# Products for later stages in other gaps of six attentions, and a first self-attention projected ahead of its root

## The chip, the cores and the metric

The kernel runs on 8 NeuronCores of one Trainium2 chip. Each core computes 2 of 16 sequences of 64 tokens with 128 features, and nothing passes between cores. The metric is the device time of the slowest core, in microseconds (us); a profiled execution gives, beside it, the span of each core from its first to its last instruction.

## The reference

Four layers in a row, each with an attention of 16 heads of 8 features in fp32. `ctx` is a second input of the same shape.

```
x  -> LN, self-attention sa0 (rotary, causal) + x
   -> LN, cross-attention ca0 to ctx (rotary) + x  -> LN, gelu MLP ff0 (512 hidden) + x
   -> LN, cross-attention ca1 to LN(ctx) + x       -> silu MLP ff1 (no norm) + x
   -> scores x.w; the 10 best tokens of a sequence take cross-attention ca2 to ctx instead of x
   -> LN, self-attention sa3 + x  -> LN, cross-attention ca3 to LN(ctx) + x
   -> LN, mixture of 8 experts, best 2 of each token, gates by softmax + x
LN(x) = (x - mean) / sqrt(var + 1e-5) * g + b
rotary(z) = z * cos + partner(z) * sin, where partner swaps the halves of each head
```

## The kernel before, in words

The program is written out by hand for five engines: TensorE (PE), VectorE (DVE), ScalarE (ACT), GpSimd (POOL) and the DMA queues of SyncE (SP) and ScalarE. Each runs its list in program order; semaphores alone order one against another, so the order on an engine is the order of the text. Activations lie transposed: 128 features on the partitions, 128 tokens (2 sequences of 64) along the row.

A layer norm takes: a product with `centre` (identity minus mean) into `ps_centred`; ScalarE's square; on TensorE a sum over partitions in two products into `ps_variance`, of which the first adds epsilon (`variance`: lines 834 and 839); ScalarE's logarithm and exponential, which leave 1/sqrt in `root` (`take_root`, lines 412 and 414). `sa0` then makes `feat` on VectorE (`features`, lines 599 and 601) and projects keys, queries (each with a copy whose halves are swapped, `turned_weight`) and values from it. Two operations with bias and table, and a sum, apply the rotary angles (`rope_biased`, lines 604 to 606).

`attention(name)` is the same for all six. `score` (line 873) writes four banks of `ps_s`, sequence by sequence. VectorE takes row maxima (line 615) and subtracts them for banks 0, 2 and 3 (line 621), ScalarE for bank 1 (line 443). TensorE turns each bank in a pair of transposes (line 961), ScalarE takes the exponential (line 451), TensorE sums denominators and outputs (line 970), VectorE takes reciprocals (line 645) and multiplies (line 653), and `join_heads` projects the result into the stream (lines 824 to 828) after `open_join` has put the old stream plus biases into `ps_centred` (line 817). In front of each pair of transposes, `between(name, at)` with `at` = 0 to 3 places products that later stages need: biases carried through weights (`fold_bias`, one column, line 892), weights with gains or with `centre` multiplied in (`fold_gain`, `fold_output`, lines 879 and 883), keys and values of the next cross-attention (line 851 for values). VectorE copies them (`copy_folds`, lines 629 and 632), ScalarE places values (`place_values`, line 426). `keep_warm` issues small products on zeros (line 803), whose results nobody reads. GpSimd multiplies gains, turns weights, adds biases to the stream (line 335) and spreads keys over slots (line 344).

The wait that holds the mask and the rotary step of `sa0` behind `late_sb`, in the list of VectorE:

```python
            features("sa0", 1)
            dve.wait_ge(ident_made, 1)
            dve.wait_ge(late_loaded, 16)
            v.tensor_copy(ident16[:, :], ident[:, :])
            v.tensor_copy(causal16[:, :], table("causal")).then_inc(mask_made, 1)
```

## Time and profile before

| | us |
|---|---|
| runs of the kernel, median of 3 | 91.6 (90.94 to 91.74) |
| the profiled execution, slowest core's device time | 90.39 |
| its span, core 1 | 88.2 |
| spans of all cores | 87.5 to 88.2 |

The span runs from the first to the last instruction of a core; the device time holds what lies around it too. Rows of a timeline read: start, duration, engine, line, operation, output and inputs, shape, how often; a bracket at the end tells how long the engine stood idle ahead of it and what released it. Several instructions of one kind are merged into one row, whose duration goes from the start of the first to the end of the last. An fp32 product counts as two matmul instructions (x2). Starts of successive rows on one engine give the time that each takes from the engine; durations hold latency as well.

### The profile page before, as it was taken

The numbers are of one execution on the slowest core, as the hardware profiler recorded it, in microseconds if no ns is written. First come the engines' busy times: TensorE is split into PE (matmuls) and PEld (weight loads), VectorE is DVE, ScalarE is ACT, GpSimd is POOL, SyncE is SP. The second block draws the span as 40 slices with busy tenths as digits, with TensorE's granted clock in tenths as the row PEclk, the third lists the DMA queues.
The fourth block names the chain that finished last, engine by engine and source line by source line (L and its number), as shares of the span: only waits on it lengthen the run. The fifth ranks groups of instructions, "written<-read, shape, count | busy, mean of one in ns | idle before, by whom it ended". The sixth has DMA issues, their size and how long they took to land.

```text
span 88.2 us, 2485 instructions; the slowest of 8 cores (87.5 to 88.2 us)
## 1 busy us (share of the span) xinstructions
PE 78.4 (89%) x1006; PEld 62.0 (70%) x1006; DVE 43.2 (49%) x148; ACT 47.7 (54%) x145; POOL 19.9 (23%) x39
## 2 busy tenths in 40 slices
PE   6997799788999998989879797999899899999980
PEld 4557568565789983758648573777467699998980
DVE  2014697646673336561397549863765255211220
ACT  0540656431736961796757232913361888885750
POOL 3270635870007037007003920002000000000000
PEclk9999999999999999999999999999999999999999
DMA  0889999999997100000000000000000000000001
GB/s 21 142 237 306 310 261 296 286 313 364 312 357 305 59 7 0 0 7 0 0 0 0 7 0 0 0 7 0 0 0 7 0 0 0 0 0 7 0 0 33
DMA packets 2907, 8.04 MB, mean 91 GB/s; under 512 B 712, under 2 KB 1616, under 8 KB 2640
## 3 DMA queue, kind: packets, MB, share of 16 engines
q1 hardware_dynamic: 2464, 7.66, 28.2%
q10 hardware_dynamic: 432, 0.23, 0.9%
q8 instruction: 8, 0.13, 0.6%
q14 instruction: 3, 0.02, 0.1%
HBM read 7.82 MB, written 0.07 MB: 89 GB/s over the span
## 4 chain that ended last, share of the span: by engine, by line
PE 63%; DVE 17%; DMA 7%; ACT 3%; issue 3%; POOL 2%; SPq 1%; DVEq 0%
PE ps_s L1119 8%; PE ps_s L961 8%; DMA late_sb<-in_late 7%; PE ps_s L970 6%; DVE row_max L615 5%; PE ps_k L1129 4%; PE ps_q L1129 4%; PE ps_s L873 3%; PE ps_k L839 2%; PE ps_s L861 2%; PE ps_x L817 2%; PE ps_x L826 2%; DVE shifted L621 2%; DVE rden L645 2%; PE ps_q L842 2%
## 5 line engine op out<-in xcount | busy, mean ns | idle before, releaser
L552 ACT ACTIVATE hid_e<-ps_s,moe_cols_sb 128x128 f32<-128x128 f32 x32 | 11.4, 367 | 3.0 <-PE ps_s L1119 1.0
L1119 PE MATMUL ps_s<-feat,moe_sb 128*128 128x128 f32 x64 | 12.0, 277 | 0.3 <-DVE feat L601 0.3
L961 PE MATMUL ps_s<-ident,shifted 128*128 128x128 f32 x48 | 9.3, 292 | 2.3 <-DVE shifted L621 2.1
L443 ACT ACTIVATE shifted<-ps_s,row_max 128x64 f32<-128x64 f32 x24 | 5.6, 315 | 9.8 <-DVE row_max L615 9.8
L615 DVE TENSOR_REDUCE row_max<-ps_s 128x4 f32<-128x256 f32 x24 | 9.0, 416 | 3.2 <-PE ps_s L873 3.2
L451 ACT ACTIVATE probs_t<-ps_s 128x256 f32<-128x256 f32 x24 | 8.7, 386 | 3.0 <-PE ps_s L961 3.0
L1119 PEld LDWEIGHTS ps_s<-feat,moe_sb 128*128 128x128 f32 x64 | 9.5, 192 | 0.6 <-DVE feat L601 0.6
L405 ACT ACT_TABLE_LOAD x6 | 7.7, 1283 | 2.2 <-issue 2.1
L645 DVE RECIPROCAL rden<-ps_s 128x64 f32<-128x64 f32 x11 | 6.1, 558 | 4.5 <-PE ps_s L970 4.4
L961 PEld LDWEIGHTS ps_s<-ident,shifted 128*128 128x128 f32 x48 | 5.2, 144 | 4.3 <-DVE shifted L621 3.1
L873 PE MATMUL ps_s<-keys,queries 32*64 32x256 f32 x96 | 6.5, 384 | 1.3 <-DVE queries L606 0.5
L803 PE MATMUL ps_s<-zeros 128*32 128x256 bf16 x37 | 6.4, 328 | 0.9 <-POOL zeros L314 0.9
L621 DVE TENSOR_TENSOR shifted<-ps_s,row_max 128x256 f32<-128x256 f32 x18 | 6.9, 413 | 0.0
L418 ACT ACTIVATE squares<-ps_x 128x128 f32<-128x128 f32 x6 | 1.7, 278 | 9.1 <-PE ps_x L826 8.0
L1129 PE MATMUL ps_q<-moe_sb,hid_e 128*128 128x128 f32 x32 | 6.3, 278 | 0.0
L1129 PE MATMUL ps_k<-moe_sb,hid_e 128*128 128x128 f32 x32 | 5.9, 280 | 0.0
L873 PEld LDWEIGHTS ps_s<-keys,queries 32*64 32x64 f32 x96 | 3.4, 131 | 3.4 <-ACT keys L475 0.8
L335 POOL TENSOR_SCALAR stream_next<-stream,cols_sb 128x128 f32<-128x128 f32 x3 | 1.8, 606 | 16.7 <-DVE stream L577 16.7
L803 PEld LDWEIGHTS ps_s<-zeros 128*32 128x32 bf16 x37 | 3.7, 112 | 2.3 <-POOL zeros L314 0.9
L970 PE MATMUL ps_s<-probs_t,late_sb 128*32 128x64 f32 x192 | 5.2, 225 | 0.0
L970 PE MATMUL ps_s<-probs_t,values 128*32 128x64 f32 x192 | 4.9, 219 | 0.0
L1129 PEld LDWEIGHTS ps_q<-moe_sb,hid_e 128*128 128x128 f32 x32 | 4.9, 192 | 0.0
(214 smaller groups left out, 149.9 us busy)
## 6 DMA issues: line engine op xcount, KB each, us to landing
moe_sb<-in_moe_w SPq DMA_DIRECT2D x2, 2048.0 KB
w_sb<-in_weights SPq DMA_DIRECT2D x4, 320.0 KB, 10.0
mlp_sb<-in_mlp_w SPq DMA_DIRECT2D x2, 512.0 KB, 9.1
w2t_sb<-in_w2t SPq DMA_DIRECT2D x1, 256.0 KB, 6.2
w_sb<-in_weights SPq DMA_DIRECT2D x1, 256.0 KB, 8.6
w_sb<-in_weights SPq DMA_DIRECT2D x1, 192.0 KB, 5.1
late_sb<-in_late SPq DMA_DIRECT2D x1, 152.0 KB, 6.0
w_sb<-in_weights ACTq DMA_DIRECT2D x1, 128.0 KB, 3.0
```

What stands on the lines that cost most here:

```text
L405: nc.scalar.preload_act_table_set(name)
L451: nc.scalar.activation(probs_t[:, b], both, ACT.Exp, scale=SCALE).then_inc(probs_ready, 1)
L552: nc.scalar.activation(hid_e[:, e % 2, c, :], ps_s[:, c, 0:P], ACT.Gelu, bias=moe_cols_sb[:, i:i + 1]).then_inc(expert_active, 1)
L615: v.tensor_reduce(row_max[:, b], scores[b % STRIPS], AX_X, ALU.max, negate=(b == ACT_BANK)).then_inc(row_max_ready, 1)
L621: v.tensor_tensor(shifted[:, b].rearrange("p (t k) -> p t k", t=SLOTS), scores[b % STRIPS], most, ALU.subtract).then_inc(shift_done, 1)
L645: v.reciprocal(rden[:, s], ps_s[:, s * STRIPS, 0:SEQ]).then_inc(den_inverted, 1)
L803: mm(bank[0:BLOCK_F, WARM_N:2 * WARM_N], zeros16[:, :].broadcast_to([P, BLOCK_F]), zeros16[:, :].broadcast_to([P, WARM_N]), start=True, st ...
L873: ins = mm(ps_s[h * SEQ:(h + 1) * SEQ, s * STRIPS + g, 0:SLOTS * SEQ], queries[r, s], keys[r, a, s].rearrange("p t k -> p (t k)"), start=n ...
L961: ins = nc.tensor.transpose(ps_s[:, b, at:at + HALVES * SEQ], shifted[:, b, j * BLOCK:(j + 1) * BLOCK], ident[:, :])
L970: ins = mm(ps_s[k * BLOCK_F:(k + 1) * BLOCK_F, s * STRIPS + (what is not None), 0:SEQ], cells[:, h * HALF_F:h * HALF_F + BLOCK_F], probs_t ...
L1119: mm(ps_s[:, c, 0:P], moe1_sb[:, e, c * P:(c + 1) * P], feat[:, :], start=True, stop=True).then_inc(expert_hidden, 1)
L1129: ins = mm(ps_e[e % 2][:, 0:D], hid_e[:, e % 2, c, :], moe2_sb[:, e, c, :], start=(c == 0), stop=(c == CH - 1))
```

## The change

The first self-attention. A weight's product with x centred and multiplied by the gain is taken before 1/sqrt is known; the root is multiplied into the rotary angles instead (`rooted_angles`), and a reduction over four parts sums product and bias parts (`rope_first`, which replaces `rope_biased`). The bias parts come from four one-column products of the weights with the norm's bias, a VectorE addition, and four ScalarE activations that scale the angle tables. GpSimd makes `feat` for the values. The turned key weight moves from ScalarE to GpSimd. Twelve warm-ups at the start become eight, eight behind the variance become four, and two stand ahead of the bias products. The mask moves from `late` to `early`; `cols` and `early` change queues, and ca0's weights are issued ahead of `late`.

The variance sums of sa0, ca0 and ca1 are opened (`open_variance`) ahead of a wait and closed (`close_variance`) behind it. In `between`, products move from 1, 2 and 3 to 0 and 1, and a new place "last" stands behind the sums of sa0 and sa3. ca1's query bias is made with ff0's hidden biases. For ca3, the bias scores of the second sequence move behind the scores of the first. Copies move: two folds of sa0 and one of sa3 to ScalarE, values of sa3 to VectorE, one key addition of ca0 to GpSimd. Parts of the diff that rename semaphores, indices and columns are left out.

```diff
@@ -279,10 +285,10 @@
...
-            sp.dma_start(early_sb[:, :], early).then_inc(early_loaded, 16)
+            sp.dma_start(cols_sb[:, :], cols).then_inc(cols_loaded, 16)
...
+            sp.dma_start(w_sb[:, 5:10, :], weights[:, 5:10, :]).then_inc(w_loaded["ca0"], 16)
...
-            sp.dma_start(w_sb[:, 5:10, :], weights[:, 5:10, :]).then_inc(w_loaded["ca0"], 16)
@@ -316,9 +322,13 @@
...
+            pool.memset(zeros_first, 0.0).then_inc(zeros_made, 1)
...
-            pool.tensor_copy(as_halves(turned_weight("sa0", "q")), turned(weight("sa0", "q"))).then_inc(q_turned, 1)
-            pool.memset(values[:, :, :, :, :].rearrange("p a b t f -> p (a b t f)"), 0.0).then_inc(zeros_made, 1)
+            for which in "kq":
+                pool.tensor_copy(as_halves(turned_weight("sa0", which)), turned(weight("sa0", which))).then_inc(sa0_turned, 1)
+            pool.memset(zeros_last, 0.0).then_inc(zeros_made, 1)
@@ -337,15 +347,24 @@
...
+                    link(pool.tensor_tensor(rope_k[:, 2], rope_k[:, 0], rope_k[:, 1], ALU.add))
...
+            pool.wait_ge(first_copied, 1)
+            pool.wait_ge(root_ready, 1)
+            pool.tensor_tensor(feat_a[:, :], centred_sb[:, :], root[:, :], ALU.mult).then_inc(pool_feat_a, 1)
+            pool.wait_ge(pool_feat_a, 1)
+            pool.wait_ge(cols_loaded, 16)
+            pool.tensor_scalar(feat[:, :], feat_a[:, :], col("sa0", "b"), None, ALU.add).then_inc(feat_ready, 1)
@@ -458,28 +477,31 @@
...
-            nc.scalar.copy(as_halves(turned_weight("sa0", "k")), turned(weight("sa0", "k"))).then_inc(k_turned, 1)
...
+            act.wait_ge(first_biases, 1)
+            for parts, b in ((rope_k, "bk"), (rope_q, "bq")):
+                nc.scalar.activation(parts[:, 2], angles("cos"), ACT.Copy, scale=small("sa0", b))
+                nc.scalar.activation(parts[:, 3], angles("sin"), ACT.Copy, scale=small("sa0", b + "r")).then_inc(first_biases_roped, 1)
+            act.wait_ge(keys_roped, 1)
+            for t in range(ACT_SLOTS):
+                ins = nc.scalar.activation(keys[:, 0, :, t, :], rope_k[:, 4], ACT.Copy, scale=table("slot")[:, t:t + 1])
+            ins.then_inc(keys_act_spread, 1)
...
-            act.wait_ge(keys_roped, 1)
-            for t in range(ACT_SLOTS):
-                ins = nc.scalar.activation(keys[:, 0, :, t, :], rope_k[:, 2], ACT.Copy, scale=table("slot")[:, t:t + 1])
-            ins.then_inc(keys_act_spread, 1)
...
+            nc.scalar.activation(ctx_squares[:, :], ps_u[:, 0:P], ACT.Square).then_inc(ctx_squared, 1)
+            nc.scalar.copy(ctx_centred[:, :], ps_u[:, 0:P]).then_inc(ctx_centred_copied, 1)
...
-            nc.scalar.activation(ctx_squares[:, :], ps_u[:, 0:P], ACT.Square).then_inc(ctx_squared, 1)
-            exponentials("sa0", (0,))
-            nc.scalar.copy(ctx_centred[:, :], ps_u[:, 0:P]).then_inc(ctx_centred_copied, 1)
-            exponentials("sa0", (1, 2, 3))
+            exponentials("sa0", range(BANKS))
+            act.wait_ge(small_copied, 1)
+            nc.scalar.copy(folded_sb[:, 0, :], fold_a)
+            nc.scalar.copy(as_halves(folded_sb[:, 1, :]), turned(fold_a)).then_inc(folds_act_copied, 1)
@@ -529,9 +551,9 @@
...
-            exponentials("sa3", (0,))
-            place_values("sa3", ps_values)
-            exponentials("sa3", (1, 2, 3))
+            exponentials("sa3", range(BANKS))
+            act.wait_ge(small_copied, ATTNS.index("sa3") + 1)
+            nc.scalar.copy(woc_sb[:, 3, :], fold_b).then_inc(woc_act_copied, 1)
@@ -652,12 +672,29 @@
...
+            def place_values_sa3():
+                dve.wait_ge(v_projected, VALUED.index("sa3") + 1)
+                for e in range(EVENS):
+                    rows = slice(e * SEQ, (e + 1) * SEQ)
+                    ins = v.tensor_copy(values[rows, ATTNS.index("sa3"), :, 0:3:2, e * HD:(e + 1) * HD],
+                                        ps_values[rows, 0:P].rearrange("p (b h d) -> p b h d", h=HALVES, d=HD))
+                ins.then_inc(values_ready, 1)
+            def rope_first(n, ps, parts, dst):
+                v.tensor_tensor(parts[:, 0:2], ps.rearrange("p (t s q) -> p t s q", t=2, s=SEQS_CORE), rooted_angles[:, :, :, :], ALU.mult).then_inc(first_products, 1)
+                dve.wait_ge(first_products, n + 1)
+                dve.wait_ge(first_biases_roped, n + 1)
+                return v.tensor_reduce(dst, parts[:, 0:4].rearrange("p t s q -> p (s q) t"), AX_X, ALU.add)
...
+                dve.wait_ge(late_loaded, 16)
@@ -673,24 +710,33 @@
...
+            dve.wait_ge(ident_made, 1)
+            v.tensor_copy(ident16[:, :], ident[:, :])
...
-            features("sa0", 1)
-            dve.wait_ge(ident_made, 1)
-            dve.wait_ge(late_loaded, 16)
-            v.tensor_copy(ident16[:, :], ident[:, :])
+            dve.wait_ge(squared, 1)
+            v.tensor_scalar(centred_sb[:, :], ps_centred, col("sa0", "g"), None, ALU.mult).then_inc(first_copied, 1)
+            dve.wait_ge(early_loaded, 16)
...
-            dve.wait_ge(early_loaded, 16)
+            dve.wait_ge(first_smalls, 2)
+            first = COLS.index(("sa0", "sbk"))
+            v.tensor_tensor(small_sb[:, 0:4], ps_u[:, 0:4], cols_sb[:, first:first + 4], ALU.add).then_inc(first_biases, 1)
+            wait_root("sa0")
+            at, width = EARLY["cos"][0], 2 * SEQ
+            v.tensor_tensor(rooted_angles[:, :, :, :], early_sb[:, at:at + width].rearrange("p (t o q) -> p t o q", t=2, o=1).broadcast_to([P, 2, SEQS_CORE, SEQ]),
+                            root[:, :].rearrange("p (o s q) -> p o s q", o=1, s=SEQS_CORE).broadcast_to([P, 2, SEQS_CORE, SEQ]), ALU.mult).then_inc(angles_rooted, 1)
+            dve.wait_ge(angles_rooted, 1)
...
-            rope_biased("sa0", "k", ps_k[:, P:3 * P], rope_k, rope_k[:, 2]).then_inc(keys_roped, 1)
+            rope_first(0, ps_s[:, 0, 0:2 * P], rope_k, rope_k[:, 4].rearrange("p s q -> p (s q)")).then_inc(keys_roped, 1)
...
-            rope_biased("sa0", "q", ps_q, rope_q, queries[:, :, :]).then_inc(queries_ready, 1)
+            rope_first(1, ps_q[:, 0:2 * P], rope_q, queries[:, :, :].rearrange("p s q -> p (s q)")).then_inc(queries_ready, 1)
...
-            rope_biased("ca0", "k", ps_k[:, P:3 * P], rope_k, rope_k[:, 2]).then_inc(keys_roped, 1)
+            v.scalar_tensor_tensor(rope_k[:, 0], by_seq(ps_k[:, P:2 * P]), col("ca0", "bk"), angles("cos"), ALU.add, ALU.mult)
+            v.scalar_tensor_tensor(rope_k[:, 1], by_seq(ps_k[:, 2 * P:3 * P]), col("ca0", "bkr"), angles("sin"), ALU.add, ALU.mult).then_inc(keys_roped, 1)
@@ -808,6 +855,8 @@
...
+                if 3 in chunks:
+                    ins = mm(ps_biases[:, CH:CH + 1], weight("ca1", "q"), col("ca1", "b"), start=True, stop=True)
@@ -865,6 +921,8 @@
...
+                    if s == 1 and name == "ca3":
+                        bias_scores(name, (1,))
@@ -898,52 +956,51 @@
...
-                if name == "sa0" and at == 1:
                     pe.wait_ge(ca0_turned, 2)
                     fold_bias("ca0", "bqr", 1)
-                    pe.wait_ge(w_loaded["ca0"], 16)
+                if name == "sa0" and at == 1:
                     fold_bias("ca0", "bo", 2).then_inc(folds_made, 1)
                 if name == "sa0" and at == 2:
                     mm(ps_k[:, P:2 * P], weight("ca0", "k"), ctx_sb[:, :], start=True, stop=True)
                     mm(ps_k[:, 2 * P:3 * P], turned_weight("ca0", "k"), ctx_sb[:, :], start=True, stop=True).then_inc(k_projected, 1)
-                if name == "sa0" and at == 3:
+                if name == "sa0" and at == "last":
+                    pe.wait_ge(ctx_squared, 1)
                     pe.wait_ge(ctx_centred_copied, 1)
-                    pe.wait_ge(ctx_squared, 1)
                     mm(ps_u[:, 2 * P:3 * P], mean_of[:, :], ctx_squares[:, :], start=True, stop=True).then_inc(ctx_variance_ready, 1)
                     project_values("ca0", ctx_sb, ps_q[:, 3 * P:4 * P])
+                    pe.wait_ge(folds_act_copied, 1)
                 if name == "ca0" and at == 0:
-                    fold_output("ca0", fold_b)
-                    fold_bias("ca1", "bq", 0).then_inc(folds_made, 1)
+                    fold_output("ca0", fold_b).then_inc(folds_made, 1)
+                    pe.wait_ge(w_loaded["ca1"], 16)
+                    pe.wait_ge(ctx1_ready, 1)
+                    project_values("ca1", ctx1_feat, ps_values)
                 if name == "ca0" and at == 1:
-                    pe.wait_ge(ctx1_ready, 1)
                     mm(ps_keys, weight("ca1", "k"), ctx1_feat[:, :], start=True, stop=True).then_inc(k_projected, 1)
-                if name == "ca0" and at == 2:
-                    project_values("ca1", ctx1_feat, ps_values)
                 if name == "ca1" and at == 0:
                     pe.wait_ge(w_loaded["ca2"], 16)
                     fold_bias("ca2", "bo", 0).then_inc(folds_made, 1)
+                    project_values("ca2", ctx_sb, ps_values)
                 if name == "ca1" and at == 1:
                     mm(ps_keys, weight("ca2", "k"), ctx_sb[:, :], start=True, stop=True).then_inc(k_projected, 1)
-                if name == "ca1" and at == 2:
-                    project_values("ca2", ctx_sb, ps_values)
                 if name == "ca2" and at == 0:
                     pe.wait_ge(tokens_copied, 1)
                     fold_output("ca2", fold_b)
-                if name == "ca2" and at == 1:
                     fold_bias("sa3", "bq", 0)
                     fold_bias("sa3", "bk", 1)
+                if name == "ca2" and at == 1:
+                    fold_bias("sa3", "bo", 2).then_inc(folds_made, 1)
+                if name == "ca2" and at == 2:
                     pe.wait_ge(diag_made, 1)
                     mm(ps_u[:, P:2 * P], mean_of[:, :], chosen_diag[:, :], start=True, stop=True).then_inc(chosen_spread, 1)
-                if name == "ca2" and at == 2:
-                    fold_bias("sa3", "bo", 2).then_inc(folds_made, 1)
                 if name == "sa3" and at == 0:
                     pe.wait_ge(feat_ready, 3)
                     project_values("sa3", feat, ps_values)
+                    fold_output("sa3", fold_b)
+                    fold_bias("ca3", "bq", 0)
                 if name == "sa3" and at == 1:
-                    fold_output("sa3", fold_b)
-                if name == "sa3" and at == 2:
-                    fold_bias("ca3", "bq", 0)
                     fold_bias("ca3", "bo", 1).then_inc(folds_made, 1)
+                if name == "sa3" and at == "last":
+                    pe.wait_ge(woc_act_copied, 2)
@@ -960,10 +1017,15 @@
...
-                pe.wait_ge(values_ready, VALUED.index(name) + 1)
+                if name != "sa3":
+                    pe.wait_ge(values_ready, VALUED.index(name) + 1)
+                if name == "sa0":
+                    pe.wait_ge(late_loaded, 16)
...
+                        if name == "sa3" and what is not None:
+                            pe.wait_ge(values_ready, VALUED.index(name) + 1)
@@ -971,6 +1033,7 @@
...
+                between(name, "last")
@@ -992,42 +1055,52 @@
...
+            open_variance()
...
-            variance("sa0")
+            close_variance("sa0")
+            keep_warm(WARM["first biases"], ps_s[:, 3])
+            pe.wait_ge(cols_loaded, 16)
...
+            mm(ps_u[:, 0:1], weight("sa0", "k"), col("sa0", "b"), start=True, stop=True)
+            mm(ps_u[:, 2:3], weight("sa0", "q"), col("sa0", "b"), start=True, stop=True).then_inc(first_smalls, 1)
+            pe.wait_ge(sa0_turned, 2)
+            mm(ps_u[:, 1:2], turned_weight("sa0", "k"), col("sa0", "b"), start=True, stop=True)
+            mm(ps_u[:, 3:4], turned_weight("sa0", "q"), col("sa0", "b"), start=True, stop=True).then_inc(first_smalls, 1)
+            pe.wait_ge(first_copied, 1)
+            mm(ps_s[:, 0, 0:P], weight("sa0", "k"), centred_sb[:, :], start=True, stop=True)
+            mm(ps_s[:, 0, P:2 * P], turned_weight("sa0", "k"), centred_sb[:, :], start=True, stop=True).then_inc(k_projected, 1)
+            project_queries(weight("sa0", "q"), centred_sb[:, :], turned_weight("sa0", "q"))
...
-            pe.wait_ge(feat_ready, 1)
-            mm(ps_k[:, P:2 * P], weight("sa0", "k"), feat[:, :], start=True, stop=True)
-            pe.wait_ge(k_turned, 1)
-            mm(ps_k[:, 2 * P:3 * P], turned_weight("sa0", "k"), feat[:, :], start=True, stop=True).then_inc(k_projected, 1)
-            pe.wait_ge(q_turned, 1)
-            project_queries(weight("sa0", "q"), feat[:, :], turned_weight("sa0", "q"))
...
-            fold_output("sa0", fold_b)
-            fold_bias("sa0", "bo", 0).then_inc(small0_made, 1)
...
+            pe.wait_ge(first_biases, 1)
...
-            project_values("sa0", feat, ps_u[:, P:2 * P])
...
+            pe.wait_ge(first_products, 1)
...
+            pe.wait_ge(feat_ready, 1)
+            project_values("sa0", feat, ps_u[:, P:2 * P])
+            fold_output("sa0", fold_b)
+            fold_bias("sa0", "bo", 0).then_inc(small0_made, 1)
...
+            open_variance()
...
-            variance("ca0")
+            close_variance("ca0")
@@ -1044,6 +1117,8 @@
...
+            pe.wait_ge(biases_ready, 2)
+            open_variance()
@@ -1105,7 +1180,7 @@
...
-            bias_scores("ca3")
+            bias_scores("ca3", (0,))
...
```

## Rows read from the trace of the kernel before

**Rows 1.** The page: its head, the granted clock, the chain by engine.

```profile
span 88.2 us, 2485 instructions; the slowest of 8 cores (87.5 to 88.2 us)
...
PEclk9999999999999999999999999999999999999999
...
PE 63%; DVE 17%; DMA 7%; ACT 3%; issue 3%; POOL 2%; SPq 1%; DVEq 0%
```

**Rows 2.** The view of all cores: span and mean granted clock.

```profile
core 3: 87.5 us, clock 1.000
...
core 6: 88.1 us, clock 1.000
```

**Rows 3.** Timeline of TensorE from 0.5 to 11 us: core 3, then core 6.

```profile
5.30 1.06 PE L803 MATMUL ps_s<-zeros 128*32 128x256 bf16 x8
...
9.74 1.09 PE L873 MATMUL ps_s<-keys,queries 32*64 32x256 f32 x16
...
5.97 1.45 PE L803 MATMUL ps_s<-zeros 128*32 128x256 bf16 x8
...
10.41 0.88 PE L873 MATMUL ps_s<-keys,queries 32*64 32x256 f32 x12
```

**Rows 4.** Timeline of core 1, all engines, 0 to 12.5 us: start, duration, engine.

```profile
5.22 0.39 PE L839 MATMUL ps_k<-squares,mean_of 128*128 128x128 f32 x2
...
5.95 0.31 ACT L414 ACTIVATE root<-logs 128x128 f32<-128x128 f32 x1
...
8.20 0.23 DVE L681 CAST ident<-ident 128x128 bf16<-128x128 f32 x1 [1.15 <-DMA late_sb<-in_late]
...
9.41 0.69 ACT L475 ACTIVATE keys<-rope_k,early_sb 128x128 f32<-128x128 f32 x2 [0.21 <-DVE rope_k L606]
...
9.93 0.36 DVE L606 TENSOR_TENSOR queries<-rope_q 128x128 f32<-128x128 f32 x1
```

**Rows 5.** The page, costliest groups: busy, mean ns of one, idle before.

```profile
L615 DVE TENSOR_REDUCE row_max<-ps_s 128x4 f32<-128x256 f32 x24 | 9.0, 416 | 3.2 <-PE ps_s L873 3.2
...
L621 DVE TENSOR_TENSOR shifted<-ps_s,row_max 128x256 f32<-128x256 f32 x18 | 6.9, 413 | 0.0
```

**Rows 6.** Timelines of TensorE, VectorE, ScalarE of core 1, 10 to 27 us.

```profile
10.43 1.09 PE L873 MATMUL ps_s<-keys,queries 32*64 32x256 f32 x16 [0.52 <-DVE queries L606]
...
12.90 0.42 PE L961 MATMUL ps_s<-ident,shifted 128*128 128x128 f32 x2
...
13.83 0.39 PE L912 MATMUL ps_u<-ctx_squares,mean_of 128*128 128x128 f32 x2
...
14.53 0.44 PE L961 MATMUL ps_s<-ident,shifted 128*128 128x128 f32 x2
...
16.02 0.49 PE L817 MATMUL ps_x<-stream_next,centre 128*128 128x128 f32 x2
16.96 0.46 PE L824 MATMUL ps_u<-heads_out,w_sb 128*128 128x128 f32 x2 [0.46 <-DVE heads_out L653]
...
12.79 0.74 DVE L621 TENSOR_TENSOR shifted<-ps_s,row_max 128x256 f32<-128x256 f32 x2
...
11.91 0.93 ACT L443 ACTIVATE shifted<-ps_s,row_max 128x64 f32<-128x64 f32 x4 [1.39 <-DVE row_max L615]
```

**Rows 7.** Timelines of core 1, later stages: five rows of TensorE, one of VectorE.

```profile
22.96 0.45 PE L851 MATMUL ps_k<-w_sb,ctx_feat 128*64 128x64 f32 x8
...
31.69 0.39 PE L834 MATMUL ps_k<-eps_col,mean_of 128*128 128x128 f32 x2
31.92 0.39 PE L839 MATMUL ps_k<-squares,mean_of 128*128 128x128 f32 x2
...
46.22 0.50 PE L892 MATMUL ps_x<-cols_sb,w_sb 128*128 128x1 f32 x4
...
55.28 0.44 PE L961 MATMUL ps_s<-ident,shifted 128*128 128x128 f32 x2 [0.41 <-DVE shifted L621]
...
61.25 0.29 DVE L754 TENSOR_TENSOR queries<-ps_q,root 128x128 f32<-128x128 f32 x1 [0.78 <-ACT root L414]
```

More of the change, by code:

```diff
@@ L98 @@
 LATE_N = _at
-WARM = {"start": 12, "first square": 2, "first root": 8}
+WARM = {"start": 8, "first square": 2, "first biases": 2, "first root": 4}
 WARM_HEADS = {"sa0": 0, "ca0": 0, "ca1": 4, "ca2": 0, "sa3": 2, "ca3": 2}
@@ L1060, in _ @@
             pe.wait_ge(keys_pool_spread, 3)
-            bias_scores("ca1")
+            bias_scores("ca1", range(SEQS_CORE))
             pe.wait_ge(queries_ready, 3)
```

85 lines of the change are left out of this document (47 added, 38 removed).

## The prediction

> **What bounds the kernel now.** The page comes first [rows 1]: the chain that ended last is 63% TensorE, 17% VectorE and 7% a wait for a DMA. TensorE's share is not arithmetic alone: it runs its products in program order, and whatever stands in front of the product that the chain needs is paid in full. The view of the cores is second [rows 2]: spans lie between 87.5 and 88.2 us. Third, the start of single cores [rows 3]: core 3 issues its first scores at 9.74 and core 6 at 10.41; taken from their spans (87.5, 88.1) that leaves 77.8 and 77.7. Core 1, the slowest, starts them at 10.43 [rows 6] of 88.2. So everything behind the first scores takes the same 77.7 us on each, and the start of the slowest core can be priced by itself. Last come the timelines, of the start [rows 4] and of the attentions [rows 6, 7], in which the reader looks for what the transposes (four pairs in each attention, T0 to T3) wait for.
>
> **The start.** Before, on core 1, the variance product starts at 5.22 and the root ends at 6.26; features and projections follow; VectorE stands until 8.20 for late_sb, which holds the mask, and queries end at 10.29 [rows 4]. Core 6 starts as late for another reason: eight warm-ups that take 1.06 on core 3 take 1.45 there [rows 3]. The granted-clock line is at full throughout [rows 1], so I read the two levels (1.2 and 2.4 GHz) from this pace; the rise falls at another moment on each core.
>
> Now: four fewer warm-ups ahead of x give at most the tenths by which x landed earlier, and I count none. The opening of the variance sum, one 128x128 product, leaves the path; before, it stood at 31.69 and its successor at 31.92 [rows 7] in a later stage, so 0.23 is its price: root at 6.0. Projections don't wait for the root; they use the centred x times its gain. Instead the path holds, behind the variance product, two warm-ups (2 x 0.13, from eight in 1.06 [rows 3]) and four one-column bias products. Two such with their latency take 0.50 [rows 7], so I take 0.2 each, 0.8; with the end of the variance product's slot they are through near 6.6 on core 1. VectorE adds the biases (0.15, an estimate for its smallest operation) and multiplies the angles by the root, 256 elements like the shift's 0.413 [rows 5]: 7.2. Then each rope has one product of 256 elements and one reduction of 512. Bounds of the reduction: 0.416, the row for 256 elements, and 0.83, twice that [rows 5]; I take 0.75, near the upper end, as elements are most of it. Both ropes need 2 x (0.41 + 0.75) less a little overlap, 2.2, against 2.1 for the casts and six operations between 8.20 and 10.29 [rows 4]. Queries come near 9.4 and scores at 9.55 on a core whose clock rises as on core 1. On a core like 6 bias products and some projections run at the lower level, 0.4 more: 9.95. The slowest of eight counts: 10.43 - 9.95, about **0.45**; bounds 0 and 1.2 (all cores rise as core 3 did).
>
> Reduction of 256 elements and product of 256 elements cost the same here, 0.416 and 0.413 [rows 5]. The Trainium skill, "VectorE: DVE Perf Modes", section "Rules for kernel authors", speaks against putting a reduction on a hot path: it calls it the slowest operation and advises to restructure. The rows agree on the rate but not on a penalty; by rate alone it is my 0.75, and a reduction slower per element than a product would make the first rival below.
>
> What hides the rest: ScalarE's four bias scalings (two of this size take 0.69 [rows 4], so 1.4) run beside VectorE's angles and products, each just ahead of its reduction. GpSimd turns both weights before the bias products need them, with a part of the clearing of values on either side, and makes the features, now for values alone, which TensorE reaches only behind projections, context product and masks. On the queues, cols and early_sb change places and ca0's 320 KB go ahead of late_sb. late_sb is now first read by the first denominators, beyond 13; behind less it had landed by 8.20 [rows 4], so some 5 us cover the move; uncovered, it would stall every sum. early_sb, 32 KB larger, would cost one for one if it landed after about 6.6.
>
> **First attention.** T1 starts at 12.90 because ScalarE's shift ends at 11.91 + 0.93 = 12.84; the bias product that leaves the place ahead of T1 gains nothing. T3 starts at 14.53, behind the context variance (13.83) and the values. VectorE's last shift ends at 12.79 + 0.74 = 13.53 [rows 6]. With both products put behind the sums, T3 starts at 13.83: 0.70, of which two successive exponentials give back 0.06. Late next: join_heads also waits for the context root. From variance product to end of root takes 6.26 - 5.22 = 1.04 [rows 4]; TensorE is through its sums at 16.02 - 0.64 = 15.4, the root is there at 16.4 and the join at 16.5, against 16.96 before [rows 6]. Gain **0.46**, not 0.64. The values of ca0 lie beside that wait; ScalarE's two fold copies lie between last exponential and context root. VectorE loses these copies and the key addition, which GpSimd takes over ahead of its spreading; GpSimd does keys before roped biases now, and TensorE needs both only at bias_scores, over a microsecond behind the join.
>
> **Later stages.** ca0's variance sum is opened before the stream arrives: 0.23 less in front of its root, **0.22** with queries as late. ca0: the values of ca1 (22.96, 0.45 with latency [rows 7]) stood in front of T2; now they lie beside the row maxima. 0.38 of issue less the 0.06 above: **0.32**. ca1 has the same: **0.32**. The third hidden-bias product (0.2) is covered by the table load that ScalarE makes ahead of gelu; without that cover it costs its 0.2. ca1's variance opening (31.69 [rows 7]) goes: 0.23, but its squares become late next: **0.15**. ca2: two bias products (46.22, 0.50 [rows 7]) leave the place ahead of T1, but the join needs GpSimd's chain too, which begins with the small biases: between 0 and 0.4; **0.15**, as the chosen-token product comes later in exchange. sa3: fold and bias leave the places ahead of T1 and T2, and placing values leaves ScalarE for VectorE, which does it beside the exponentials: between 0 and ca0's 0.32; **0.18**, since TensorE's stand of 0.41 ahead of T0 at 55.28 [rows 7] must now hold both products. ca3: half of the bias scores move behind the first scores, so queries (61.25 + 0.29 = 61.54 [rows 7]) become the limit instead of TensorE: **0.13**. The experts are untouched.
>
> **Sum.** 0.45 + 0.46 + 0.22 + 0.32 + 0.32 + 0.15 + 0.15 + 0.18 + 0.13 = 2.38, of which 1.93 behind the first scores. The profiled execution took 90.39 (span 88.2 and 2.2 around it), so it would take 88.0. The median of the shown runs is 91.6, 1.2 higher; I put the difference on it: 91.6 - 2.4 = **89.2**.
>
> **Rivals.** The start gives nothing: bias products, angles and 512-element reductions replace root and features one for one. For it: the ropes are no shorter, 2.2 against 2.1. Against it: the wait for late_sb goes on core 1. Time 91.6 - 1.93 = 89.7.
>
> The gaps overflow: what moved ahead of T0 delays T0. For it: the 0.41 ahead of sa3's T0 is as long as what comes into it. Against it: a late T0 costs nothing while T1 waits for ScalarE's shift. If T0 slips in three attentions and T3's gain halves there, 0.45 is lost, and with the ca2 and sa3 terms 0.8: 90.0.
>
> The clock rises late. Four warm-ups are gone, TensorE may stand idle ahead of x, and one-column products are light work. For it: eight warm-ups already differ by 0.4 between cores [rows 3]. A later rise on the slowest core doubles projections, context and masks (0.9 + 0.2 + 0.5); with 1.0 of that open, the start is 0.5 worse instead of 0.45 better: 90.2. The other side is the same mechanism held longer: variance product and warm-ups through at 5.8, then twice 3.1 (bias products 0.8, projections 0.9, context 0.2, masks 0.5, values 0.4, folds 0.3) puts scores at 12.0, 1.6 late, and doubled scores, transposes and sums of the first attention add 1.3: 2.9 - 1.93 = 1.0 slower, **92.6**. It decides where the lower level lasts beyond about 12 us on any core.
> The Trainium skill, "TensorE: Matmul & The Clock Gate", section "Part 1: The HAM clock gate (the "warmup" mystery)", says that recent activity releases the clock and that the moment varies from run to run. The two paces in rows 3 agree that it varies; by that rule fewer warm-ups make this rival, by the rows TensorE is hardly less busy than before.
>
> **How the numbers follow.** Forecast 0.50; start gives nothing 0.22; overflow 0.13; late rise 0.10; low through the first attention 0.05. The predicted time is 89.2. The range reaches 90.7, where a late rise meets a part of the overflow, and down to 88.2, where the start gains 1.2 and later terms reach their upper bounds; left out are the slower rival and the outer parts of the others. A measurement of this kernel tells 1% (0.9 us) from no change: below 90.7 lie the first three and most of the fourth, less what two of them together would cost: faster 0.85, same 0.10, slower 0.05.
>
> **What would show it.** Right: first scores of the slowest core near 9.95 and 75.8 behind them; no wait for late_sb; T3 close behind T2 in the first four attentions; at the first join a wait for the context root. Wrong: T0 behind a fold rather than VectorE's shift; bias products or projections at the slower pace beyond 7; a reduction over 0.83; ScalarE's first shift late by more than a tenth because keys, folds and copies are queued ahead of it.

## The result, and the profile after

| | before | changed |
|---|---|---|
| median of 20 runs each, same chip | 90.54 us (90.28 to 95.19) | 94.55 us (91.55 to 99.31) |
| profiled execution, span of the slowest core | 90.39, 88.2 | 94.54, 92.4 |

The kernel became slower. The ratio is 1.0144, 95% interval 1.0106 to 1.0181; ratios leave out runs in which cores lie far apart, and since here those late cores are the kernel's own (14 of 20 runs, 94.47 to 95.11 us; a fifteenth, 99.31, shows a lower granted clock besides), the medians above, over all runs, say more. The forecast was 89.2, counted from the 91.6 of three runs; as a difference it was 2.4 faster, and measured is 4.0 slower (94.55 - 90.54).

The page after: its head, the granted clock, the chain by engine.

```profile
span 92.4 us, 2498 instructions; the slowest of 8 cores (86.4 to 92.4 us)
...
PEclk9999999999999999999999999999999999999999
...
PE 76%; DVE 11%; ACT 4%; issue 4%; POOL 2%; DVEq 0%; POOLq 0%
```

TensorE's share of the chain went from 63% [rows 1] to 76%, and the wait for a DMA (7%) is gone. The view of the cores shows what the head only hints at.

```profile
core 2: 86.4 us, clock 1.000
core 3: 90.0 us, clock 1.000
core 4: 92.4 us, clock 0.998
...
core 7: 86.4 us, clock 1.000
```

Before, the spans lay within 0.7 us [rows 2]; now two cores are faster than any was, and six are later by 1 to 4 us. So the same program has two starts. TensorE of core 4, the slowest:

```profile
3.85 0.61 PE L850 MATMUL ps_s<-zeros 128*32 128x256 bf16 x2
...
5.65 0.59 PE L1067 MATMUL ps_u<-cols_sb,w_sb 128*128 128x1 f32 x2
6.10 0.57 PE L1068 MATMUL ps_u<-cols_sb,w_sb 128*128 128x1 f32 x2
...
9.37 1.04 PE L850 MATMUL ps_s<-zeros 128*32 128x256 bf16 x4
...
13.48 1.98 PE L931 MATMUL ps_s<-keys,queries 32*64 32x256 f32 x16
...
18.75 1.06 PE L1018 MATMUL ps_s<-ident,shifted 128*128 128x128 f32 x4
```

And of core 7, which is level with core 4 up to 4.4 us (the rows go on through three attentions, for the steps below):

```profile
5.03 0.39 PE L850 MATMUL ps_s<-zeros 128*32 128x256 bf16 x2
5.35 0.38 PE L1067 MATMUL ps_u<-cols_sb,w_sb 128*128 128x1 f32 x2
5.60 0.36 PE L1068 MATMUL ps_u<-cols_sb,w_sb 128*128 128x1 f32 x2
...
7.33 0.62 PE L850 MATMUL ps_s<-zeros 128*32 128x256 bf16 x4
...
10.11 1.09 PE L931 MATMUL ps_s<-keys,queries 32*64 32x256 f32 x16 [0.38 <-DVE queries L694]
...
13.29 0.60 PE L1018 MATMUL ps_s<-ident,shifted 128*128 128x128 f32 x4
...
16.29 0.49 PE L873 MATMUL ps_u<-heads_out,w_sb 128*128 128x128 f32 x2
...
19.31 1.09 PE L931 MATMUL ps_s<-keys,queries 32*64 32x256 f32 x16
...
24.82 0.49 PE L875 MATMUL ps_x<-heads_out,woc_sb 128*128 128x128 f32 x2
...
27.27 0.36 PE L859 MATMUL ps_k<-cols_sb,w_sb 128*128 128x1 f32 x2
...
28.68 0.39 PE L881 MATMUL ps_k<-eps_col,mean_of 128*128 128x128 f32 x2
28.91 1.05 PE L1125 MATMUL ps_x<-hid,w2c_sb 128*128 128x128 f32 x8
...
30.70 0.47 PE L889 MATMUL ps_k<-squares,mean_of 128*128 128x128 f32 x2
...
32.27 1.09 PE L931 MATMUL ps_s<-keys,queries 32*64 32x256 f32 x16
```

Read the distance between starts: a bias product takes 0.42 to 0.45 on core 4 and 0.22 to 0.25 on core 7, four warm-ups 0.96 against 0.55; the first scores last 1.98 against 1.09. Core 4 is at the lower of the two levels (1.2 and 2.4 GHz) to beyond 19 us, though TensorE has no idle time in any of its rows from 0.88 to there; core 7 rose at about 4.9, and the five late cores beside core 4 rose between 12.2 and 13.4. The granted-clock line reads full on both and is no help. First scores start at 13.07 to 13.80 on the six late cores and at 10.21 and 10.11 on cores 2 and 7; before, at 9.74 to 10.43 [rows 3, 6]. Behind the scores the early cores take 76.3 us (86.4 - 10.1), 1.4 less than the 77.7 of before, and so does late core 0 (89.3 - 13.13 = 76.2), whose clock rose just ahead of them; core 4, which rose later, takes 78.9.

### The profile page after: what moved, and what is told of

Same layout as the page of the kernel before. It is cut to its first block, busy times and chain, and to the rows that moved or that the text cites. A ratio compares the mean times of both kernels' runs of the same rounds, so it can differ in the third digit from the quotient of the medians.

```text
span 92.4 us, 2498 instructions; the slowest of 8 cores (86.4 to 92.4 us)
## 1 busy us (share of the span) xinstructions
PE 86.0 (93%) x1008; PEld 67.5 (73%) x1008; DVE 45.5 (49%) x144; ACT 49.5 (54%) x149; POOL 21.5 (23%) x44
## 4 chain that ended last, share of the span: by engine, by line
PE 76%; DVE 11%; ACT 4%; issue 4%; POOL 2%; DVEq 0%; POOLq 0%
PE ps_s L1194 8%; PE ps_s L1018 8%; PE ps_s L1032 6%; PE ps_s L931 5%; PE ps_s L850 4%; PE ps_k L1204 4%; PE ps_q L1204 4%; DVE row_max L632 3%; PE ps_k L889 3%; PE ps_x L866 3%; PE ps_x L875 2%; PE ps_k L881 2%; ACT shifted L462 2%; PE ps_q L898 2%; PE ps_u L877 2%
## 5 line engine op out<-in xcount | busy, mean ns | idle before, releaser
L574 ACT ACTIVATE hid_e<-ps_s,moe_cols_sb 128x128 f32<-128x128 f32 x32 | 11.4, 368 | 3.0 <-PE ps_s L1194 1.0
L1018 PE MATMUL ps_s<-ident,shifted 128*128 128x128 f32 x48 | 10.3, 322 | 0.7 <-DVE shifted L638 0.3
L931 PE MATMUL ps_s<-keys,queries 32*64 32x256 f32 x96 | 7.6, 429 | 0.9 <-ACT queries L552 0.4
L1018 PEld LDWEIGHTS ps_s<-ident,shifted 128*128 128x128 f32 x48 | 5.8, 161 | 3.2 <-DVE shifted L638 1.2
L599 DVE TENSOR_TENSOR stream<-ps_u,stream_next 128x128 f32<-128x128 f32 x8 | 2.3, 289 | 5.5 <-PE ps_u L1148 2.3
```

The lines of the kernel that those rows point to most:

```text
L574: nc.scalar.activation(hid_e[:, e % 2, c, :], ps_s[:, c, 0:P], ACT.Gelu, bias=moe_cols_sb[:, i:i + 1]).then_inc(expert_active, 1)
L931: ins = mm(ps_s[h * SEQ:(h + 1) * SEQ, s * STRIPS + g, 0:SLOTS * SEQ], queries[r, s], keys[r, a, s].rearrange("p t k -> p (t k)"), start=n ...
L1018: ins = nc.tensor.transpose(ps_s[:, b, at:at + HALVES * SEQ], shifted[:, b, j * BLOCK:(j + 1) * BLOCK], ident[:, :])
```

## The experiments

Twelve kernels in four sets; each set ran on one chip beside the kernel before, whose median there stands in the table. The table has medians of all runs, the range of core spans over them, and first scores by core in the profiled execution.

| | us | before | core spans | first scores |
|---|---|---|---|---|
| e1_start12 | 92.35 | 91.51 | 86.5 to 90.3 | 10.2 to 11.3, one 13.95 |
| e3_wide_biases | 90.87 | 91.51 | 86.1 to 89.2 | 9.9 to 12.6 |
| e4_old_start | 91.62 | 91.51 | 85.9 to 89.9 | 9.7 to 11.3 |
| e5_before_start8 | 91.43 | 91.51 | 87.6 to 90.3 | 10.4 to 11.4 |
| e6_wide_start12 | 90.97 | 91.20 | 86.5 to 88.9 | 10.2 to 11.4, one 12.60 |
| e7_light_behind | 95.57 | 91.20 | 87.1 to 93.7 | 12.6 to 14.1 |
| e8_before_light | 95.86 | 91.20 | 89.8 to 93.7 | 12.0 to 13.5 |
| e9_wide_adds | 90.92 | 91.20 | 86.2 to 88.9 | 10.6 to 11.0, one 12.50 |
| e10_dense_gaps | 90.11 | 90.99 | 86.5 to 89.6 | 10.8 to 11.5 |
| e11_open_first | 91.28 | 90.99 | 86.6 to 89.4 | 10.8 to 11.5, two 13.0 |
| e12_dense_thin | 89.89 | 90.95 | 86.4 to 87.9 | 10.2 to 11.6 |
| e13_old_start_dense | 90.19 | 90.95 | 85.8 to 88.2 | 9.8 to 11.6 |

The theory: the changed start gives TensorE thinner work (four warm-ups fewer, one-column products) while its clock is still low, and the rise comes late. The rival: the new start is longer by its own steps, and the clock is incidental. Cores 2 and 7 of the changed kernel already speak against it, for the same steps put their scores at 10.21 and 10.11, as early as before.

**Warm-ups or one-column products.** One edit each on the changed kernel:

```diff
-WARM = {"start": 8, ...
+WARM = {"start": 12, ...                                   # e1_start12
-mm(ps_u[:, 0:1], weight("sa0", "k"), col("sa0", "b"), ...  # and three more
+mm(ps_u[:, 0:P], weight("sa0", "k"), col("sa0", "b").broadcast_to([P, P]), ...  # e3_wide_biases
```

> The changed kernel with twelve warm-ups ahead of x again instead of eight. Theory A (the four missing warm-ups let TensorE's clock rise late): all cores issue first scores by about 10.6, spans 86.5 to 87.3, time 88.8 to 89.8. Theory B (the light one-column bias products behind the variance product keep the clock down): most cores stay late as in the changed kernel, spans up to 92.4, time 92 to 94.6. Theory C, the rival (the new start is longer by its own steps and the clock is incidental): the paces differ less, but the time stays above 91.

> The changed kernel with the four one-column bias products widened to 128 equal columns; same order, same slots at full clock (0.22 each). Theory B: with dense products in that place the clock rises on all cores as in the kernel before, first scores by 10.6, time 88.8 to 90. Theory A: nothing changes, several cores start scores beyond 13, time 92 to 94.6. Theory C: time as changed, above 91.5.

Each took away most of the lateness, neither all. With twelve warm-ups seven cores of the profiled execution rose early (scores by 11.3) and one not. Over its four runs 9 of 32 cores end at 90.1 to 90.3, the rest by 87.5, and the median is still above that of the kernel before. With wide products (128 equal columns, of which one is read) every core rose by about 10 and none was left at the lower level in its scores: 0.9927 (0.9898 to 0.9955) of the time before. Widening costs TensorE nothing even at the lower level: in the pair shown below, the second projection behind the four products starts at 8.80 with wide and at 8.81 with thin ones.

**The kernel before with fewer warm-ups; its start with the new attentions.** The second takes the order of products, loads and rotary steps up to the first scores, and the warm-ups, from the kernel before, and all else from the changed one.

```diff
-WARM = {"start": 12, "first square": 2, "first root": 8}
+WARM = {"start": 8, "first square": 2, "first root": 8}   # e5_before_start8
```

> The kernel before with eight warm-ups ahead of x instead of twelve, nothing else. Theory A: the clock rises late on several cores, first scores beyond 11 there, time 92 or more. Theory B and C: eight warm-ups behind the variance and full products follow, so the rise comes as before or slightly later, time 90.2 to 91.0.

> The start of the kernel before (features, projections, twelve and eight warm-ups, late_sb ahead of ca0's weights) with the moved products of the attentions and the opened variances of the change. All theories: first scores at 9.7 to 10.5 as before; behind them 76.2 to 76.4, as on the two cores of the changed kernel whose clock rose early (86.4 less 10.1 and 10.2), instead of 77.7. Time 89.0 to 89.4, ratio to before 0.983 to 0.988. If the moved products gain only where the start changes too: 90.5.

Twelve warm-ups made eight in the old kernel cost no time that the runs can tell: 1.0026 (0.9987 to 1.0066). So the missing warm-ups alone don't explain the result. The old start with the new attentions confirmed the 76.2 to 76.3 us behind the scores (best run 89.71), but its other three runs had one to three cores at 88.8 to 89.9: a late rise is not the new start's alone. Those runs left no trace, so this is read from their spans. The kernel before has spans up to 89.7 on that chip too, at the full granted clock; with 77.7 behind the scores that puts the scores at 12.0.

**Both mends; the same work elsewhere; one-column products in the old kernel.** e6_wide_start12 is the two edits above together; e7_light_behind has the four thin products, otherwise unchanged, as the last products ahead of the four "first root" warm-ups.

```diff
 # e8_before_light: the kernel before, 8 warm-ups at the start
             variance("sa0")
-            keep_warm(WARM["first root"], ps_s[:, 3])
+            keep_warm(2, ps_s[:, 3])
+            pe.wait_ge(cols_loaded, 16)
             pe.wait_ge(qk_loaded, 16)
+            for which in "kqkq":
+                mm(ps_u[:, 0:1], weight("sa0", which), col("sa0", "b"), start=True, stop=True)
```

> The changed kernel with both mends of its start at once: the four bias products written 128 columns wide, and 12 warm-ups ahead of the first product in place of 8. If the late clock comes of thin work (few warm-ups and one-column products) in the time in which the clock is decided, each mend takes away one part of it, and no core should be left at the half pace: the warm-ups behind the variance product at 0.13 us apiece, the projections at 0.22 us apiece, first scores at 10.1 to 11.0 on all eight cores, spans 86.3 to 87.4, 89.0 to 89.8 us in all. If the start is late by its own steps or the clock is a matter of chance from core to core, some core stays at scores after 11.7 and a span over 88.5, and the time stays at 90.4 or above, as with the wide products alone (90.87).

> The changed kernel with 8 warm-ups, its four one-column bias products moved from ahead of the four projections to behind them. If one-column products hold the clock down only by standing in the time in which it is decided, the 128-column projections now stand there, and the result should be like that of the wide bias products: first scores by 12.6 at the latest, no span over 89.5, 90.5 to 91.3 us. If what held it down is the sum of the thin work ahead of the scores, wherever it stands, the result should be that of the changed kernel: scores at 13.1 to 13.8 on several cores, spans to 92 and more, 92.5 to 94.5 us.

> The kernel before with 8 warm-ups ahead of its first product, and with 2 warm-ups and four one-column products (written into a bank that is overwritten later, so nothing else changes) in place of its 8 warm-ups behind the variance product. If one-column products at this place are enough to hold the clock down, the old start shows it as well: the projections at 0.43 us apiece on at least two cores, their first scores after 11.8 in place of 10.4 to 11.3, spans over 89.5, 92 to 94.5 us. If the late clock belongs to the other parts of the new start (the projections ahead of the root, the wait for x), the time stays that of the old kernel with 8 warm-ups, 91.0 to 91.7 us, with scores by 11.5 on every core.

The last is the clearest run of the study. Against e5_before_start8, which lost nothing, it has four thin products, whose result nobody reads, in the place of six warm-ups: 1.0506 (1.0453 to 1.0559) of the time before. TensorE of its core 3:

```profile
6.11 1.87 PE L1004 MATMUL ps_u<-cols_sb,w_sb 128*128 128x1 f32 x8
7.84 0.77 PE L1006 MATMUL ps_k<-feat,w_sb 128*128 128x128 f32 x2
...
12.70 1.98 PE L873 MATMUL ps_s<-keys,queries 32*64 32x256 f32 x16
```

The projections run at half pace, and the scores (1.98) still do. TensorE's row is as full as in e5_before_start8: 8.69 and 8.68 of the 9.10 us from 0.9 to 10.0 on core 3. The edit takes six warm-ups out as it puts the thin products in, so it does not tell which of the two matters; e3_wide_biases and the pair below, in which the four products alone differ, show that the products do. Moving the thin products behind the projections did not help either (95.57): place alone is not it. That kernel also shows a second cost, on its early cores: biases that come later hold the ropes, and TensorE stands 1.05 for the queries (scores 12.64 on core 4). With both mends one to three cores remained late in five of six runs (90.97 us). This is the outcome that the expectation had kept for chance or a start late by its own steps: the two mends together were not enough. The rows of the late core in the profiled execution and those of the late core of e1_start12 make a pair, equal to 0.01 us up to 6.5. First e1_start12, core 5 (thin products), then e6_wide_start12, core 0 (wide):

```profile
5.97 0.61 PE L850 MATMUL ps_s<-zeros 128*32 128x256 bf16 x2
6.51 0.59 PE L1067 MATMUL ps_u<-cols_sb,w_sb 128*128 128x1 f32 x2
...
10.22 1.04 PE L850 MATMUL ps_s<-zeros 128*32 128x256 bf16 x4
...
11.78 1.06 PE L1084 MATMUL ps_s<-causal,ident 128*128 128x256 bf16 x4
```

```profile
5.97 0.61 PE L850 MATMUL ps_s<-zeros 128*32 128x256 bf16 x2
6.51 0.80 PE L1067 MATMUL ps_u<-cols_sb,w_sb 128*128 128x128 f32 x2
...
10.11 0.62 PE L850 MATMUL ps_s<-zeros 128*32 128x256 bf16 x4
...
10.98 0.60 PE L1084 MATMUL ps_s<-causal,ident 128*128 128x256 bf16 x4
```

Behind wide products the next warm-ups run at full pace (0.62), behind thin ones at half (1.04), and the pace rises only around 13.4. The runs bear the pair out: the late cores end at 88.8 to 88.9 in e6_wide_start12 (8 of 48) and at 90.1 to 90.3 in e1_start12.

**The reductions.** Wide products, twelve warm-ups, and two additions for each reduction:

```diff
-return v.tensor_reduce(dst, parts[:, 0:4].rearrange("p t s q -> p (s q) t"), AX_X, ALU.add)
+link(v.tensor_tensor(parts[:, 0:2], parts[:, 0:2], parts[:, 2:4], ALU.add))
+return v.tensor_tensor(dst, parts[:, 0], parts[:, 1], ALU.add)
```

> As the first of this set, and each of the two reductions over four terms, which took 1.03 us in the changed kernel, in place of it an addition of 256 elements and one of 128. By the neighbours (0.41 us for a product of 256, 0.25 for one of 128, some 0.06 for the wait between them) the pair takes 0.65 to 0.7 us, so keys come 0.35 and queries 0.7 us earlier. TensorE has its mask, value and fold products until 9.6 us on a core with an early clock, so that first scores come at 9.6 in place of 10.1: 0.4 to 0.5 us less than the first of this set, 88.5 to 89.3 us. If the reductions were not what the scores waited for, nothing changes against the first of this set.

Half of it came. VectorE of its core 2, from the additions of the keys:

```profile
8.26 0.42 DVE L694 TENSOR_TENSOR rope_k<-rope_k 128x256 f32<-128x256 f32 x1
8.72 0.29 DVE L695 TENSOR_TENSOR rope_k<-rope_k 128x128 f32<-128x128 f32 x1
8.93 0.42 DVE L691 TENSOR_TENSOR rope_q<-ps_q,rooted_angles 128x256 f32<-128x256 f32 x1
9.38 0.67 DVE L694 TENSOR_TENSOR rope_q<-rope_q 128x256 f32<-128x256 f32 x1
```

From its start to that of the next operation the keys' pair takes 0.67 (8.26 to 8.93) in place of 0.95 (7.53 to 8.48 in the changed kernel, shown below); the queries' addition takes 0.67 while GpSimd spreads the keys that have just come (9.16 to 9.77). TensorE's idle time ahead of the scores fell from 0.49 to 0.22, and the best run from 89.62 to 89.41; the medians don't show it, since the latest core sets them.

**More work ahead of the rise.** On e9_wide_adds, two warm-ups more behind the product of x and two behind the variance product (e10); the opening product moved ahead of nine warm-ups (e11); and e10 with thin bias products again (e12).

```diff
-WARM = {"start": 12, "first square": 2, "first biases": 2, "first root": 4}
+WARM = {"start": 12, "first square": 4, "first biases": 4, "first root": 4}   # e10, e12
-keep_warm(WARM["start"], ps_s[:, 3])
-pe.wait_ge(sums_made, 1)
+keep_warm(3, ps_s[:, 3])                                                        # e11
+pe.wait_ge(sums_made, 1)
 open_variance()
+keep_warm(WARM["start"] - 3, ps_s[:, 3])
```

> As the kernel with wide bias products, 12 warm-ups and two additions, with two more warm-ups behind the product of x and two more behind the variance product. In that kernel seven cores had the full pace by 6.2 us and one had it only at about 10.2, with nothing in its rows up to 6 us that set it apart: the work was the same on all. If the late core is one on which the products of 128 columns and 4 byte elements between 3.5 and 6.5 us were still too thin, four warm-ups more in this stretch (0.43 us more on a core at half pace that far, 0.4 at most at full pace, of which 0.2 is slack ahead of the scores) make it rise with the others: no span over 87.8, 89.4 to 89.9 us in nearly every run. If the late core is chance that more work of TensorE doesn't touch, one to three cores a run stay at 88.8 to 89.5, and the time at 90.9 to 91.3.

> As the kernel with wide bias products, 12 warm-ups and two additions, with the opening product of the variance moved from behind the twelve warm-ups to behind the third of them: the same work of TensorE in another order, the warm-ups 0.59 us nearer to the product of x. If dense work between 3.5 and 6.5 us is what the late core lacks, this has part of the effect of four more warm-ups and costs nothing: 89.0 to 89.6 us in most runs, spans up to 87.5. If the amount of work from the start on counts and not its order, or the late core is chance, the runs stay as they were: 90.9 to 91.0 in most, one to three cores at 88.8.

> As the kernel with wide bias products, 12 warm-ups, two additions and four more warm-ups in the gaps (90.11 us, spans to 88), with the four bias products one column wide again. In that kernel the full pace came on every core before or at 6.4 us, ahead of the four bias products (6.6 to 7.7). If one-column products matter only for a core that has not risen by then, the time stays at 90.0 to 90.3 us in most runs, and in a run in which a core misses its rise, that core's span is not 89.6 but over 91. If one-column products slow the clock on every core wherever they stand, scores come after 11.7 on several cores, and the time is over 91.5.

Order changed nothing (e11: one or two late cores in four of six runs). Four warm-ups more did: in five of six runs of e10 no core was above 88.0, in the sixth one at 89.6; 0.9898 (0.9859 to 0.9938) of the time before. And where every core has risen by then, as in the profiled execution of e12, thin products are harmless: 0.9899 (0.9858 to 0.9941), six of six runs without a late core. Its latest core, 7:

```profile
5.67 0.80 PE L890 MATMUL ps_k<-squares,mean_of 128*128 128x128 f32 x2
6.39 0.82 PE L851 MATMUL ps_s<-zeros 128*32 128x256 bf16 x4
7.15 0.38 PE L1068 MATMUL ps_u<-cols_sb,w_sb 128*128 128x1 f32 x2
7.39 0.36 PE L1069 MATMUL ps_u<-cols_sb,w_sb 128*128 128x1 f32 x2
```

The pace rises inside the four warm-ups (0.82 lies between 0.6 and 1.04), and the thin products behind them are 0.23 apart.

**Is the new start worth anything?** e4_old_start with four warm-ups in place of two behind the product of x:

> The attentions of the changed kernel behind the start of the kernel before, with 4 warm-ups in place of 2 behind the product of x, so that fewer cores rise late. The stages behind the first scores took 76.2 to 76.3 us in the changed kernel as with the old start, 77.7 in the kernel before. With scores at 9.9 to 11.5 us the spans are 86.2 to 87.8: 89.4 to 90.0 us, and the new start, even with every core at full pace, is worth nothing or less than nothing (its kernel with dense gaps: scores at 10.8 to 11.5, 90.11). If the new start is worth its predicted 0.45 us, this kernel takes 90.5 or more.

90.19, ratio 0.9900 (0.9859 to 0.9942), like e10 and e12 to 0.3 us: the new start, mended, equals the old one. What remains of the change is its attentions.

## Why the prediction was wrong

**The step that failed: the start.** It priced the clock of the slowest core at 0.4 for "bias products and some projections"; on core 4 everything up to the scores ran at half pace and scores started at 13.48 in place of 9.95. Of the 4.2 us by which the slowest span grew (88.2 to 92.4), 3.05 lie ahead of the scores (13.48 - 10.43) and 2.6 in the first attention at half pace (78.9 - 76.3); the moved products give 1.5 back.

The prediction had this mechanism as its rival on the slower side, with the right condition (lower level beyond about 12 us on any core), and gave it 0.05. Its price was a quarter of what came: 1.0 slower, from scores 1.6 late and 1.3 behind them, against 4.0. (Its 92.6 lies nearer to 94.55 than that only because it starts from 91.6.) The reason it named for dismissing it, that "TensorE is hardly less busy than before", holds and yet is no reason: core 4's row is full from 0.88 on, and e8 kept TensorE as busy as e5 did and lost 5%. A full row of the engine did not bring the clock up there. Two of the signs of being wrong that it wrote down appeared: projections at the slower pace beyond 7 (core 4, up to 9.37) and a reduction over 0.83. The slowest of eight counts, and rows 3 had already shown a spread between cores, which was read as a matter of 0.4 us.

The Trainium skill, "TensorE: Matmul & The Clock Gate", section "Why this matters for your kernels", advises to keep TensorE busy without a break so that the full clock comes. The trace differs: on core 4 it was busy from 0.88 to past 13 (all of the 9.10 us from 0.9 to 10.0), and the clock did not come. The section "Part 1: The HAM clock gate (the "warmup" mystery)" has the moment vary from run to run; the trace agrees that it varies, here from core to core of one execution, between 3.5 and 9.7 us on the eight cores of e6.

**The reductions.** Taken at 0.75 with 0.83 as upper bound; measured on core 7, VectorE:

```profile
7.07 0.43 DVE L691 TENSOR_TENSOR rope_k<-ps_s,rooted_angles 128x256 f32<-128x256 f32 x1
7.53 1.03 DVE L694 TENSOR_REDUCE rope_k<-rope_k 128x128 f32<-128x512 f32 x1
...
8.92 1.04 DVE L694 TENSOR_REDUCE queries<-rope_q 128x128 f32<-128x512 f32 x1
```

The first rope starts at 7.07, near the 7.2 that was forecast. But two ropes take 2.9 (7.07 to 9.96) and not 2.2, which alone uses up the 0.45 of the start: scores at 10.11 on a core with an early clock, 9.55 forecast. Doubling the 0.416 of rows 5 was not safe: that one reduces 256 elements to 4 in PSUM, this one 512 to 128, with each four lying 128 apart. No run tells which of these differences matters. The Trainium skill, "VectorE: DVE Perf Modes", "Rules for kernel authors", had warned of the operation; the prediction weighed it and kept to the rate.

**Behind the scores.** From core 1 before (starts from its timeline) and core 7 after:

| stretch | before | after | gain | predicted |
|---|---|---|---|---|
| sa0 scores to join | 6.53 | 6.18 | 0.35 | 0.46 |
| to ca0 scores | 3.17 | 3.02 | 0.15 | 0.22 |
| ca0 scores to join | 5.84 | 5.51 | 0.33 | 0.32 |
| to ca1 scores | 7.44 | 7.45 | -0.01 | 0.15 |
| ca1 scores to join | 5.84 | 5.51 | 0.33 | 0.32 |
| ca2 scores to join | 6.39 | 6.33 | 0.06 | 0.15 |
| sa3 scores to join | 5.75 | 5.55 | 0.20 | 0.18 |
| to ca3 scores | 2.58 | 2.45 | 0.13 | 0.13 |
| ca3 scores to join | 5.45 | 5.51 | -0.06 | 0 |
| the rest | 28.78 | 28.78 | 0.00 | 0 |
| sum | 77.77 | 76.29 | 1.48 | 1.93 |

The transposes go as forecast: T3 now stands right behind T2 (x4, 13.29 on core 7), and the gains of ca0 and ca1 came to 0.01. The first join waits for the context root, as forecast. ScalarE of core 7:

```profile
15.53 0.37 ACT L506 ACTIVATE ctx_logs<-ps_u,eps_col 128x128 f32<-128x128 f32 x1 [0.83 <-PE ps_u L969]
15.93 0.31 ACT L508 ACTIVATE ctx_root<-ctx_logs 128x128 f32<-128x128 f32 x1
```

The root ends at 16.24 and the join starts at 16.29; logarithm and root come 0.1 later than reckoned. The clear miss is ca1's variance. Its opening moved from 31.69 [rows 7] to ahead of the eight hidden products (28.68, 28.91), and the third hidden-bias product (27.27) went ahead of them too. Gelu starts 3.3 behind the join on ScalarE in both kernels (29.28 - 25.97, 28.14 - 24.82), so the table load covers the third product there, as forecast; in TensorE's own list nothing covers the two products. Before, TensorE had 0.17 to spare in that place, 0.39 between these two starts for a product that takes 0.22:

```profile
29.40 0.39 PE L817 MATMUL ps_x<-stream_next,centre 128*128 128x128 f32 x2
29.79 1.17 PE L1050 MATMUL ps_x<-hid,w2c_sb 128*128 128x128 f32 x8
```

Now it is busy without a gap from 28.46 to the variance product, which starts only 0.08 earlier behind gelu than before (2.56 for 2.64) and itself takes 0.08 longer (0.47 for 0.39). A product gains by moving only if it moves into idle time. In ca2 the later limit held, at the lower end of its range. The late loads and the gaps that might overflow cost nothing that these rows show.

## What to carry to other kernels

Price the start of a kernel by the pace of each core's own rows, not by a clock column, and give the slowest core's spread a term: one late core in eight is the time. Before replacing warm-ups by useful but thin products, see on every core whether the clock has risen by then; broadcasting the thin operand to full width costs nothing here, and with eight warm-ups more, and two additions for each reduction, the changed kernel took 89.89 in place of 94.55 us (e12), 0.99 of the time of the kernel before. A moved product is a gain only where the trace shows the engine idle in the new place.

## What the runs showed of the hardware beyond that

VectorE's cast of `ident` took 1.05 us in place of 0.23 [rows 4] where GpSimd cleared values from 1.85 to 2.91 beside it, the mask's cast 0.44 in place of 0.19 beside the second clearing, and an addition with two inputs in SBUF 0.67 in place of 0.42 beside GpSimd's spreading. The first, on core 7, and GpSimd's row beside it:

```profile
1.95 1.05 DVE L714 CAST ident<-ident 128x128 bf16<-128x128 f32 x1 [0.67 <-POOL ident L323]
```

```profile
1.85 1.06 POOL L327 MEMSET values<- 128x1152 f32 x1
```

The Trainium skill, "SBUF — State Buffer", section "SBUF: two separate sides", has GpSimd share a pair of ports with some of VectorE's operations, and one of the two holds it for a whole instruction; the cast's end at 3.00, just behind the clearing's at 2.91, agrees.

What stays open is why one core rises at 3.5 us and another, with the same rows, at 6.5 or 9.7, for no row before the rise tells them apart; and whether one late core in six runs of e10 against none in e12 is more than chance, as that run left no trace.
